# The place where VectorE waits for three broadcast vectors in an attention and FFN kernel

**Trace summary.** One profiled execution on the slowest core, in us unless ns is written; L12 is line 12 of the kernel. 1 busy time (PEld: TensorE's weight loads), 2 busy tenths in 40 slices (PEclk: granted clock), 3 DMA queues, 4 the chain that ended last, 5 costly groups with the idle time before them and its releaser, 6 DMA issues.

```text
span 4497.9 us, 88842 instructions; the slowest of 8 cores (4469.3 to 4497.9 us)
## 1 busy us (share of the span) xinstructions
PE 4253.9 (95%) x32192; PEld 2536.4 (56%) x32192; DVE 2768.5 (62%) x4393; ACT 1503.2 (33%) x2076; POOL 499.4 (11%) x700
## 2 busy tenths in 40 slices
PE   7999999996899999999989999999968999999998
PEld 5444444442775857758454444444427668485673
DVE  6677767777554664646456666676675646465462
ACT  5444445546211211112244444445462112021120
POOL 0355555553000000000000000000000000000000
PEclk9999999999889999999999999999999999999999
DMA  5333333333454645545441010010025645455544
GB/s 161 88 71 80 71 73 85 63 69 98 136 169 136 191 145 152 178 136 165 150 150 52 27 32 25 27 36 18 20 76 162 188 139 170 144 175 160 147 125 133
DMA packets 255374, 497.81 MB, mean 111 GB/s; under 512 B 31842, under 2 KB 77156, under 8 KB 252004
## 3 DMA queue, kind: packets, MB, share of 16 engines
q1 hardware_dynamic: 231140, 448.07, 33.0%
q0 software_dynamic: 23808, 44.06, 5.4%
HBM read 418.61 MB, written 81.79 MB: 111 GB/s over the span
## 4 chain that ended last, share of the span: by engine, by line
PE 82%; issue 6%; DVE 6%; ACT 5%; DMA 1%; SPq 0%; DVEq 0%; ACTq 0%
PE ps_sc L886 13%; PE ps_j L698 13%; PE ps_sc L906 7%; PE ps_j L923 7%; PE ps_j L886 7%; PE ps_o L780 6%; PE ps_j L709 6%; PE ps_sc L753 6%; PE ps_s L923 4%; PE ps_o L923 4%; PE ps_s L886 3%; PE ps_o L886 3%; DVE arena_r L1344 3%; PE ps_s L790 2%; ACT arena_r L1052 2%
## 5 line engine op out<-in xcount | busy, mean ns | idle before, releaser
L1052 ACT ACTIVATE arena_r<-ps_sc,negm_s 128x1024 f32<-128x1024 f32 (+2 forms) x640 | 601.0, 984 | 921.1 <-PE ps_sc L753 851.6
L698 PE MATMUL ps_j<-arena_x,arena_r 128*128 128x512 bf16 x3072 | 701.1, 381 | 24.5 <-DVE arena_r L1173 18.4
L1344 DVE TENSOR_TENSOR arena_r<-arena_r 128x1024 bf16<-128x1024 f32 (+2 forms) x640 | 674.1, 1091 | 5.7 <-DVE arena_r L1338 0.5
L1338 DVE CAST arena_r<-arena_r 128x1024 bf16<-128x1024 f32 (+2 forms) x616 | 384.2, 626 | 440.9 <-ACT arena_r L1052 402.6
L698 PEld LDWEIGHTS ps_j<-arena_x,arena_r 128*128 128x128 bf16 x3072 | 286.3, 98 | 402.5 <-issue 85.0
L780 PE MATMUL ps_o<-arena_r 128*64 128x512 bf16 (+3 forms) x3840 | 421.4, 355 | 62.1 <-DVE arena_r L1344 54.3
L753 PE MATMUL ps_sc<-arena_r 64*128 64x512 bf16 (+3 forms) x3840 | 411.8, 348 | 12.6 <-ACT arena_r L1052 12.6
L886 PE MATMUL ps_sc<-arena_r 128*128 128x256 bf16 x3072 | 407.3, 277 | 2.6 <-ACT arena_r L1087 2.6
L1379 DVE TENSOR_TENSOR arena_r<-arena_r,ps_sc 128x256 f32<-128x256 f32 x672 | 281.4, 419 | 188.5 <-PE ps_sc L886 163.6
L709 PE MATMUL ps_j<-arena_r,arena_x 128*128 128x256 bf16 x3072 | 356.2, 274 | 43.4 <-DVE mx_s L1183 24.3
L923 PE MATMUL ps_j<-arena_r,arena_x 128*128 128x512 bf16 x1536 | 396.0, 380 | 0.0
(11 more groups left out here) (110 smaller groups left out, 5096.2 us busy)
## 6 DMA issues: line engine op xcount, KB each, us to landing
arena_r<-scr_gu SPq DMA_DIRECT2D x672, 256.0 KB, 3.4
arena_r<-scr_wd SPq DMA_DIRECT2D x384, 256.0 KB, 2.7
arena_r<-x SPq DMA_DIRECT2D x64, 512.0 KB, 4.3
arena_r<-sums SPq DMA_DIRECT2D x256, 64.0 KB, 2.0
scr_o<-arena_r SPq DMA_DIRECT2D x128, 128.0 KB, 1.9
arena_r<-scr_o SPq DMA_DIRECT2D x32, 512.0 KB, 5.2
y<-arena_r SPq DMA_DIRECT2D x32, 512.0 KB, 2.9
scr_x<-arena_x SPq DMA_DIRECT2D x6, 2048.0 KB, 10.3
```

Source lines behind the costliest of these rows:

```text
L698: ins = pe.matmul(bank[:, 0:512], w[kind][:, dc * 128:(dc + 1) * 128], xn(hl, dc, i * 512, 512), start=m == 0, stop=m == 23)
L1052: act.activation(PF32[h][:, 512 - n0:512 + n1], psc[:, h * 1024 + 512 - n0:h * 1024 + 512 + n1], AF.Exp, bias=negm_s[:, (u % 2) * 2 + h:(u ...
L1338: ve.tensor_copy(PH[G % 2][h][:, part], PF32[h][:, part]).then_inc(v_cast, 1)
L1344: ve.tensor_sub(PL[G % 2][h][:, part], PF32[h][:, part], PH[G % 2][h][:, part]).then_inc(v_ph, 1)
```

**Starting point.**

- time, median of 3 runs: 4479.78 us
- profiled execution, its own time: 4499.54 us
- its span, slowest core (core 7): 4497.9 us
- spans of the eight cores: 4469.3 to 4497.9 us
- granted TensorE clock, core 7: 0.984 of full speed
- granted TensorE clock, fastest core (core 2): 0.99 of full speed
- PE busy: 4253.9 us (95%)
- VectorE (DVE) busy: 2768.5 us (62%)
- ScalarE (ACT) busy: 1503.2 us (33%)
- GpSimd (POOL) busy: 499.4 us (11%)
- chain that ended last, by engine: PE 82%, issue 6%, DVE 6%, ACT 5%, DMA 1%

**Computes.**

```python
x = L0_attn_x                                    # [16, 2048, 1024]
xn = _layernorm(x, axis=-1)
# attention: 16 heads of 64, causal softmax, output projection, second layer norm
q, k, v = split_heads(xn @ Wq + bq), split_heads(xn @ Wk + bk), split_heads(xn @ Wv + bv)
att = softmax(where(causal, q @ k.T / sqrt(64), -inf))
y = merge_heads(att @ v) @ Wo + bo
s = (y - mean(y)) * rsqrt(var(y) + 1e-5) * gamma + beta
# FFN on the same normalised rows: hidden size 3072, int weights times 1/127
h = silu(xn @ wg.T) * (xn @ wu.T)
g = silu(h @ wd.T)
x = x + s * g
```

**Patch.** VectorE's program has one wait for the three loads at the entry of the FFN stage, ahead of the first sum. It is taken out there and put at the head of `second_norm`, for the first block of rows of each sequence alone, with the same value. The loads themselves, their place in SyncE's queue and all other waits stay as they are.

```diff
                 def second_norm(N):
+                    if N % NBLK == 0:
+                        ve.wait_ge(ld_vec, 48 * (N // NBLK + 1))
                     for m in range(4):
                         i = m // 2
                         cols = slice((m % 2) * 512, (m % 2 + 1) * 512)
...
-                ve.wait_ge(ld_vec, 48 * (b + 1))
                 ve.wait_ge(st_x, 16 * 3 * (b + 1))
                 for blk in range(NQB):
                     N = b * NBLK + blk * 2
```

**Estimate beforehand.** The prediction took the kernel to be bound at both FFN-stage entries by the load of beta, which delays VectorE's first Strassen sum. Its sum was 4479.8 - 21.7 + 2 = 4460 us, range 4452 to 4473 us.

**Effect.** Change in run time: -0.47%.

The kernel after takes 4455.99 us, the kernel before 4477.03 us (medians of 5 runs each): a ratio of 0.9953, 95% interval 0.9936 to 0.9971. In some executions one die ran at a lower granted clock and took longer; the ratios, the times quoted for the experiments and the figures by core are those of executions and dies without that.

The account below looks back on a forecast made before the run.

Parts of the forecast that it names:

- The gaps go nearly whole: At both FFN-stage entries, the first sum frees the bank before TensorE ends the fifth product, removing 10.07 + 11.62 = 21.7 us.
- All of it lies on the path: At both FFN-stage entries, the whole 21.7 us counts toward the time, since TensorE drives the FFN stage behind the gap.
- The moved wait costs nothing: At the second norm, an FFN block later, the vectors have long landed, so the wait there adds no time.
- The give-back: Twelfth weight slice, queued behind beta: on time in the first FFN stage, about 2 us late in the second.
- The rival: Behind the first FFN entry, clock falls to 0.8 in timed runs: 28.6 us on top, about 4489 us; no separate chance.

**Why the prediction was right.**

The main cause of the gain is shown: at both entries of the FFN stage TensorE stood still, 9 to 12 us on every core, for one thing alone, the first Strassen sum, which VectorE did not begin because it waited in program order for three vectors that it reads only an FFN block later. VectorE's row of that sum before, core 7, first entry, names the load in its bracket:

```profile
1154.06 0.42 DVE L1379 TENSOR_TENSOR arena_r<-arena_r,ps_sc 128x256 f32<-128x256 f32 x1 [10.97 <-DMA arena_r<-beta]
```

With the wait moved TensorE no longer waits for that sum on any core; the stretch from the first Strassen matmul to the first output projection falls from 162.9 to 149.3 us and from 160.9 to 148.9 us (medians of eight cores), and the time from 4477.03 to 4455.99 us.

**The gaps go nearly whole: right.** The prediction took TensorE's two standstills on core 7, 10.07 + 11.62 = 21.7 us, off the time; medians over the cores are 10.7 and 10.4 us. It held that the first sum would free the PSUM bank that the sixth product needs before TensorE ends the fifth; after, on core 3, the first sum starts at 1147.30 and the sixth product at 1149.16 with no idle time.

**All of it lies on the path: right, and tested.** The prediction let the whole standstill count, since TensorE drives the FFN stage. With the wait moved for the first sequence alone the time fell by about half (ratio 0.9974) and the second stretch stayed at 160.9 us. With the wait moved and 11.8 us of useless additions in its place, with no load in it, the time was again that of before (4477.65 and 4479.92 us). With the wait kept and the same additions behind it, it rose to 4500.29 us, one for one. So it is the lateness of the first sum that costs, whatever causes it, and no slack behind the entry takes it up.

**The moved wait costs nothing: right.** At its new place, ahead of the second norm, the vectors have long landed: VectorE waits there for the output projection and on no core for their loads.

**Missed: a slow restart.** The sum had no term for what follows a standstill. Before, on core 3, the first groups of eight matmuls behind the gap started 1.66 and 1.71 us apart where the pace is 0.87, and the granted clock was 0.50 there and 1.00 from the fifth group on: the 1.2 GHz level of TensorE's clock instead of the 2.4 GHz one. That cost 1.4 to 2.8 us per entry, 2.2 us by the median, 4.4 us in all, and after it is gone: behind the fifth product the groups keep 0.87 us. The Trainium skill, page "TensorE: Matmul & The Clock Gate", section "What's actually happening", says that "the default state is throttled, and activity releases the throttle"; the trace agrees, with the lower level for two to four groups (the last in part) behind 9 to 12 us of standstill. Gaps of 1.9 us in front of the fifth product show no such start; a wait of 5.21 us on core 6 after does, at a granted clock of 0.50.

**The give-back: right in place, small in size.** The prediction gave back about 2 us because the twelfth weight slice is queued behind the load of beta and would now come late. After, TensorE waits for that slice 0 to 1.6 us per entry on seven cores (2.2 us in all on core 3) and 5.2 us once on core 6, where the slow restart behind it makes the stretch 156.5 us; the median is under half a microsecond per entry. With the vectors queued behind three more slices the wait moved to the fifteenth slice, 13.09 us in transit, and the stretches did not change. The Trainium skill, page "DMA: Bandwidth & Descriptors", section "Queues, rings and completion order", says that each engine consumes a ring's descriptors in order; that fits the 8.97 and 13.09 us of the first slice behind the vectors, against medians of 3.5 and 3.7 us for all slices of the same two cores.

**The sum against the time.** Gaps of 21.1 us, 4.4 us of restart and about half a microsecond back make 25 us, and the median core of die 0 fell by that much, from 4474.2 to 4449.1 us. The time, that of the slowest core, fell by 21.0 us, and the forecast said 19.7. That these two lie so close is partly luck. Put right, the two terms (no restart, the give-back too large) make a gain of 25 us, about 5 us more than forecast, and most of the difference did not reach the slowest core: the mean span of all cores fell by 24.0 us, from 4469.5 (six executions, taken beside the experiments) to 4445.5 (four). Of the 4 us between 4455.99 and the forecast of 4460, 2.8 us are the kernel before itself, at 4479.78 when the forecast was made and 4477.03 beside the kernel after. Core 3, the slowest after, gained 11.5 + 11.8 = 23.3 us in the two stretches, but came to its first entry 1.65 us later than before (1137.56 for 1135.91), and its span fell by 20.6 us. Why the cores differ by up to 16 us after (4437.7 to 4453.5) was not tried.

**The rival did not come.** The strongest way to no gain was that the clock, granted at 0.8 behind the first entry on two cores of the profile before (187 to 189 us for the stretch instead of 163), would be so in the timed runs too and cost 28.6 us. It did not: in the profile after no slice of any core is below 0.9 and no stretch is over 156.5 us, and the slowest cores took 4452.6 to 4460.3 us. What set it off before stays open.

**What to carry to other kernels.**

A wait at the head of a stage holds back everything its engine does there in program order, also what needs none of the data; put it at the first reader, and look in the chain of waits for a load whose data nobody nearby reads. Price it as the gap on the engine that drives the stage plus that engine's restart, and ask what the gap hid: here the weight slices queued behind the load, worth a microsecond or so at most entries and 5.2 us at one. A delay without the load, in the same place, tells quickly whether the lateness or the transfer costs.

**What was not expected of the hardware.**

A standstill of TensorE cost more than its length: about 2.2 us beyond 9 to 12 us, and no more, 2.0 us by the median, when it was 20 to 24 us (stretches longer by 23.6 us for 23.6 us of work put in). Putting 768 KB of slices ahead of 1.5 MB of vectors in one queue did not remove a wait of up to 2 us, it moved it three slices on, and the transit of the first slice behind the vectors grew from 8.97 to 13.09 us on the cores shown.
